# Local attention of layer 3: the division by the row sums moved behind the weighing of the values

## The diff under test

Probabilities stay unscaled. The weighing swaps its two sides, so that the output has rows on the partitions: for each head and window 64x64, laid out by pairs of windows. VectorE inverts the sums of a pair of blocks in four pieces of 64 partitions and multiplies the output by them while it takes it out of PSUM, into a new buffer `own`. TensorE then turns the result back in four transposes, through the two banks that the probabilities are turned in, and ScalarE copies it to `otok`. The orders of slots 34 to 56 are other strings. The new functions:

```diff
@@ -2281,11 +2281,22 @@
     NP3, NT3 = 3, 3
     TURN, WEIGH = 2, 3
     S, PT, O = (0, 1), (2, 3), 4
-    scores, negmax, exps, inverted, scaled, turned, pT_ready, av, o_out = (note(n) for n in (
-        "scores", "negmax", "exps", "inverted", "scaled", "turned", "pT_ready", "av", "o_out"))
+    scores, negmax, exps, inverted, divided, turned, copied, av = (note(n) for n in (
+        "scores", "negmax", "exps", "inverted", "divided", "turned", "copied", "av"))
     left, ready = before.left.seen_by("l3_layer"), before.lane
     prob = m.core[:, 0:NP3 * L].rearrange("p (s n) -> p s n", s=NP3)
     pT = m.core[:, NP3 * L:(NP3 + NT3) * L].rearrange("p (s n) -> p s n", s=NT3)
+    own = m.core[:, (NP3 + NT3) * L:(NP3 + NT3 + 2) * L].rearrange("p (s n) -> p s n", s=2)
+
+    def turn_of(u):
+
+        return u + (0 if u < 4 else (u - 2) // 2)
+
+    def back_of(c):
+
+        return 3 * c + 4 if c < 3 else 11
+
+    turns = U + 4
...
@@ -2299,6 +2310,15 @@
         return v[:, n // 2, LHD * (2 * c + e):LHD * (2 * c + e + 1)]
 
     def tensor(pe):
+        def turn_back(c):
+            at = back_of(c)
+            pe.wait_ge(divided, c + 1)
+            pe.wait_ge(copied, at - 1)
+            for t in range(NT):
+                ins = nc.tensor.transpose(m.ps[:, PT[at % 2], t * P:(t + 1) * P], own[:, c % 2, t * P:(t + 1) * P],
+                                          m.weight["ident"])
+            ins.then_inc(turned, 1)
+
         for i in range(U + WEIGH):
             yield i
             if i < U:
@@ -2325,95 +2345,119 @@
                 ins.then_inc(scores, 1)
             if TURN <= i < U + TURN:
                 u = i - TURN
-                pe.wait_ge(scaled, u + 1)
+                at = turn_of(u)
+                pe.wait_ge(exps, 4 * (u + 1))
                 if u == 0:
                     left(pe, "turn banks")
-                if u >= 2:
-                    pe.wait_ge(pT_ready, u - 1)
+                if at >= 2:
+                    pe.wait_ge(copied, at - 1)
                 for r in range(4):
-                    ins = nc.tensor.transpose(m.ps[:, PT[u % 2], r * P:(r + 1) * P], prob[:, u % NP3, r * P:(r + 1) * P],
+                    ins = nc.tensor.transpose(m.ps[:, PT[at % 2], r * P:(r + 1) * P], prob[:, u % NP3, r * P:(r + 1) * P],
                                               m.weight["ident"])
                 ins.then_inc(turned, 1)
             if i >= WEIGH:
                 u = i - WEIGH
                 c, half = units[u]
-                pe.wait_ge(pT_ready, u + 1)
+                pe.wait_ge(copied, turn_of(u) + 1)
                 if u == 0:
                     before.pre(pe)
                     before.core(pe)
                 if half == 0 and c >= 1:
-                    pe.wait_ge(o_out, c)
-                for r in range(4):
-                    n = 4 * half + r
-                    for e in range(2):
-                        ins = nc.tensor.matmul(m.ps[64 * e:64 * e + 64, O, n * WIN:(n + 1) * WIN], value(n, c, e),
-                                               pT[:, u % NT3, r * P + 64 * e:r * P + 64 * e + 64], start=True, stop=True)
+                    pe.wait_ge(divided, c)
+                for t, e in ((0, 0), (0, 1), (1, 0), (1, 1)):
+                    at = (2 * half + t) * P + LHD * e
+                    for j in range(2):
+                        r = 2 * t + j
+                        ins = nc.tensor.matmul(m.ps[64 * j:64 * j + 64, O, at:at + LHD],
+                                               pT[:, u % NT3, r * P + 64 * e:r * P + 64 * e + 64],
+                                               value(4 * half + r, c, e), start=True, stop=True)
                 ins.then_inc(av, 1)
+                if half == 0 and c >= 1:
+                    yield i + 0.7
+                    turn_back(c - 1)
+        yield U + WEIGH + 0.7
+        turn_back(3)
 
     def scalar(act):
-        for i in range(U + TURN):
-            yield i + 0.6
+        for i in range(U + TURN + 3):
+            if i < U + TURN:
+                yield i + 0.6
             if i < U:
                 act.wait_ge(negmax, i + 1)
                 if i == 0:
                     left(act, "probabilities")
+                if i % 2 == 0:
+                    left(act, f"sums {i // 2}")
                 if i >= NP3:
-                    act.wait_ge(turned, i - NP3 + 1)
+                    act.wait_ge(turned, turn_of(i - NP3) + 1)
                 for r in range(4):
                     nc.scalar.activation(prob[:, i % NP3, r * P:(r + 1) * P], bank(m, S[i % 2])[:, r * P:(r + 1) * P],
                                          ACT.Exp, bias=m.nm[:, 4 * i + r:4 * i + r + 1],
                                          accum_out=m.sums[:, 4 * i + r:4 * i + r + 1]).then_inc(exps, 1)
-            if i >= TURN:
+            if i >= 6 and i % 2 == 0:
+                c = (i - 6) // 2
+                yield i + 0.65
+                at = back_of(c)
+                act.wait_ge(turned, at + 1)
+                if c == 0:
+                    before.read(act)
+                nc.scalar.copy(a.otok[:, c, :], bank(m, PT[at % 2])).then_inc(copied, 1)
+            if TURN <= i < U + TURN:
                 u = i - TURN
-                act.wait_ge(turned, u + 1)
+                at = turn_of(u)
+                act.wait_ge(turned, at + 1)
                 if u == 0:
                     left(act, "turned")
                 if u >= NT3:
                     act.wait_ge(av, u - NT3 + 1)
-                nc.scalar.copy(pT[:, u % NT3, :], bank(m, PT[u % 2])).then_inc(pT_ready, 1)
+                nc.scalar.copy(pT[:, u % NT3, :], bank(m, PT[at % 2])).then_inc(copied, 1)
 
     def vector(dve):
         for i in range(U + WEIGH):
-            yield i + 0.3
             if i < U:
+                yield i + 0.3
                 dve.wait_ge(scores, i + 1)
                 nc.vector.tensor_reduce(m.nm[:, 4 * i:4 * i + 4], blocks(bank(m, S[i % 2])), AX.X, ALU.max,
                                         negate=True).then_inc(negmax, 1)
-            if 1 <= i <= U:
-                u = i - 1
-                dve.wait_ge(exps, 4 * i)
-                nc.vector.reciprocal(m.rsum[:, 4 * u:4 * u + 4], m.sums[:, 4 * u:4 * u + 4]).then_inc(inverted, 1)
-                dve.wait_ge(inverted, i)
-                p = blocks(prob[:, u % NP3, :])
-                nc.vector.tensor_tensor(p, p, m.rsum[:, 4 * u:4 * u + 4].unsqueeze(2).to_broadcast([P, 4, P]),
-                                        ALU.mult).then_inc(scaled, 1)
-            if i >= WEIGH:
-                u = i - WEIGH
-                c, half = units[u]
-                if half == 1:
-                    dve.wait_ge(av, u + 1)
-                    if c == 0:
-                        before.read(dve)
-                    nc.vector.tensor_copy(a.otok[:, c, :], bank(m, O)).then_inc(o_out, 1)
+            if i >= WEIGH and units[i - WEIGH][1] == 1:
+                yield i + 0.5
+                c = units[i - WEIGH][0]
+                inv = m.rsum[:, 8 * c:8 * c + 8]
+                dve.wait_ge(av, 2 * c + 2)
+                dve.wait_ge(exps, 8 * c + 8)
+                for e in range(2):
+                    for j in range(2):
+                        ins = nc.vector.reciprocal(m.rsum[64 * j:64 * j + 64, 8 * c + e:8 * c + 8:2],
+                                                   m.sums[64 * e:64 * e + 64, 8 * c + j:8 * c + 8:2])
+                ins.then_inc(inverted, 1)
+                if c == 0:
+                    left(dve, "own")
+                if c >= 2:
+                    dve.wait_ge(turned, back_of(c - 2) + 1)
+                dve.wait_ge(inverted, c + 1)
+                nc.vector.tensor_tensor(own[:, c % 2, :].rearrange("p (n d) -> p n d", d=LHD),
+                                        bank(m, O).rearrange("p (n d) -> p n d", d=LHD),
+                                        inv.unsqueeze(2).to_broadcast([P, 2 * NT, LHD]), ALU.mult).then_inc(divided, 1)
 
     def done(eng):
-        eng.wait_ge(o_out, 4)
+        eng.wait_ge(copied, turns)
 
     def exps_all(eng):
         eng.wait_ge(exps, 4 * U)
 
-    def turned_all(eng):
-        eng.wait_ge(turned, U)
-        eng.wait_ge(inverted, U)
-
-    def pT_all(eng):
-        eng.wait_ge(pT_ready, U)
+    def probs_turned(eng):
+        eng.wait_ge(turned, turn_of(U - 1) + 1)
+
+    def sums_read(c):
+        return lambda eng: eng.wait_ge(inverted, c + 1)
 
     def weighed_all(eng):
         eng.wait_ge(av, U)
 
-    leaves = Left("l3_layer", done, **{"score banks": exps_all, "probabilities": turned_all, "turn banks": pT_all,
-                                       "turned": weighed_all})
+    leaves = Left("l3_layer", done, **{"score banks": exps_all, "probabilities": probs_turned, "turn banks": done,
+                                       "turned": weighed_all, "own": done})
+    for c in range(4):
+        leaves.parts[f"sums {c}"] = sums_read(c)
```

(103 more changed lines are left out.)

160 lines of the change are left out of this document (49 added, 111 removed), and 8 rows, old and new, of the table SLOT_ORDERS.

## The computation

```python
h = shift_token(x)
qkv = h @ wqkv
q, k, v = jnp.split(qkv, 3, axis=-1)
...
q = l2norm(q) * qs
k = l2norm(k) * ksc
q, k = rotary_xpos(q, k)
o = local_attention(q, k, v)
...
def local_attention(q, k, v):
    ...
    sim = jnp.einsum('bhwid,bhwjd->bhwij', bq, bk)
    ...
    sim = jnp.where(mask, -jnp.finfo(sim.dtype).max, sim)
    attn = jax.nn.softmax(sim, axis=-1)
    out = jnp.einsum('bhwij,bhwjd->bhwid', attn, bv)
```

## Baseline

| what | us |
|---|---|
| median of 3 runs | 3129.53 |
| lowest and highest | 3119.51, 3137.19 |
| span of the profiled execution | 3123.3 |
| TensorE busy over the span | 2749.7 (88%) |
| VectorE busy | 2224.2 (71%) |
| ScalarE busy | 1703.5 (55%) |
| GpSimd busy | 794.2 (25%) |

### Its profile

The page is one execution under the profiler, slowest core; times in us unless marked ns, Lnnn a source line. Parts: engine busy times, 40 slices in busy tenths (PEclk is TensorE's granted clock), DMA queues, the critical chain, the costliest instruction groups (busy, mean ns, idle before and its releaser), DMA issues.

```text
span 3123.3 us, 66472 instructions
## 1 busy us (share of the span) xinstructions
PE 2749.7 (88%) x25741; PEld 1757.8 (56%) x25741; DVE 2224.2 (71%) x5316; ACT 1703.5 (55%) x4158; POOL 794.2 (25%) x809
## 2 busy tenths in 40 slices
...
DMA packets 134803, 159.51 MB, mean 51 GB/s; under 512 B 82901, under 2 KB 109781, under 8 KB 132954
## 3 DMA queue, kind: packets, MB, share of 16 engines
q1 hardware_dynamic: 131962, 150.08, 15.7%
...
## 4 chain that ended last, share of the span: by engine, by line
PE 47%; DVE 24%; ACT 10%; issue 8%; POOL 4%; DMA 3%; SPq 0%; DVEq 0%; POOLq 0%; ACTq 0%; another core or an unknown queue 0%
DVE nm L1221 5%; PE ps L1180 3%; PE ps L1955 3%; PE ps L1121 3%; PE ps L1157 3%; PE ps L565 3%; ACT hand L529 3%; PE ps L2157 3%; PE ps L418 2%; PE ps L2323 2%; PE ps L642 2%; DVE pre L2243 2%; PE ps L297 2%; PE ps L263 2%; PE ps L1551 1%
## 5 line engine op out<-in xcount | busy, mean ns | idle before, releaser
L1221 DVE TENSOR_REDUCE nm<-ps 128x2 f32<-128x256 f32 (+2 forms) x704 | 424.5, 637 | 87.1 <-PE ps L1121 50.1
L1270 ACT ACTIVATE core<-ps 128x512 f32<-128x512 f32 x672 | 359.1, 590 | 93.9 <-PE ps L1162 59.1
L359 POOL TENSOR_TENSOR rstd<-ve,weights 128x4 f32<-128x4 f32 x80 | 83.2, 1040 | 941.7 <-DVE ve L336 878.5
L2229 POOL TENSOR_TENSOR pre<-pre,sin 128x512 f32<-128x512 f32 x128 | 234.8, 1854 | 226.3 <-ACT pre L2200 199.6
L1121 PE MATMUL ps<-hand 128*128 128x128 bf16 (+4 forms) x1024 | 246.2, 315 | 44.0 <-DVE nm L1221 39.2
L529 ACT COPY hand<-ps 64x512 bf16<-64x512 bf16 x336 | 195.2, 581 | 126.7 <-PE ps L565 77.6
L1157 PE MATMUL ps<-hand 128*128 128x128 bf16 (+4 forms) x1024 | 223.0, 305 | 14.6 <-ACT hand L529 9.2
L2363 ACT ACTIVATE core<-ps,nm 128x128 f32<-128x128 f32 x512 | 182.5, 381 | 62.8 <-DVE nm L2380 62.0
L2234 POOL TENSOR_TENSOR ss<-ss,weights 128x16 f32<-128x16 f32 x64 | 195.9, 3061 | 71.0 <-DVE ss L2249 69.2
L2157 PE MATMUL ps<-weights,pre 128*128 128x512 f32 x384 | 203.2, 632 | 7.6 <-ACT pre L2203 4.5
L263 PE MATMUL ps<-identb 128*128 128x256 bf16 x1180 | 182.3, 283 | 18.3 <-PEq L3008 14.0
...
## 6 DMA issues: line engine op xcount, KB each, us to landing
...
core<-shear SPq DMA_DIRECT2D x128, 64.0 KB, 2.2
...
```

Of the source, the lines that this page charges most:

```text
L1221: nc.vector.tensor_reduce(nm_of(unit), src, AX.X, ALU.max, negate=True).then_inc(negmax, 1)
L1270: nc.scalar.activation(prob8[:, i % PROBS, 0:w], m.ps[:, RING[at % NR], 0:w], ACT.Exp).then_inc(ring_out, 1)
L2229: ins = nc.gpsimd.tensor_tensor(o[:, :, :, z:z + hl], x[:, :, :, y0:y0 + hl], sn[:, t, :, z:z + hl].unsqueeze(2).to_broadcast([P, 2, LH, h ...
```

## Measured

The edit cost 1.1% of the run time.

The changed kernel takes 3161.4 us (median of 4 runs, 3151.9 to 3167.2) against 3128.4 us for the kernel before, run beside it (3119.5 to 3137.2). The ratio is 1.0107, 95% interval 1.0077 to 1.0138: slower by 33 us.

What follows compares the result with a forecast made beforehand. VectorE's order of work was taken to mostly set the pace, TensorE close behind. Per slot, 2.5 us gained less about 1 us given back, over 16 slots, made -24 us: 3106 us, range 3072 to 3145.

Steps and rivals of the forecast that it cites:

- VectorE's order of work mostly sets the pace: In the sixteen local-attention slots, VectorE's named lines hold 46.8% of the chain of waits, TensorE's 16.7%.
- the whole share of VectorE shrink by a tenth: In each local-attention slot, VectorE's half of the chain shrinks by a tenth, which gives 2.5 us.
- TensorE's and ScalarE's added work costs about 1 us a slot, 16 us: Per local-attention slot, sixteen transposes (+2.6 us) and four ScalarE copies (+2.5 us) give back about 1 us through the chain.
- The count of work: Busy time per local-attention slot: VectorE net about -4.4 us, TensorE +2.6 us, ScalarE +2.5 us.
- its rival, that TensorE is already the limit: In local-attention slots TensorE's 2.6 us add in full: +42 us, 3171 us, about 3150 half hidden; slower: chance 0.20.
- the new orders can move either outcome by some 10 us: The changed orders of slots 34 to 56 can shift the forecast or its rival by some 10 us.
- the longer end is a matter of 1.2 us after the last block: At each local-attention slot's end, turn and copy are added, about 1.2 us.

## Afterwards

### Why the prediction was wrong

The forecast was 3106 us, faster by 24 us; it took 3161 us, slower by 33. Below, "the new end" is what the change adds behind the weighing: four inversions and a dividing eviction on VectorE, four transposes on TensorE and a copy by ScalarE for each pair of blocks. "Fourteen slots" are fourteen of the sixteen local-attention slots, measured in the trace from first row maximum to first row maximum. The loss was put together step by step, each step one kernel:

| step | us, median | change | fourteen slots, us |
|---|---|---|---|
| kernel before | 3128 | | 721.7 |
| no inversion and scaling of probabilities, weighing with swapped sides | 3116 | -12 | 704.5 |
| new orders, same work | 3138 | +22 | 726.9 |
| inversions in pieces, division, copy by ScalarE | 3147 | +9 | 735.3 |
| sixteen transposes a slot: the changed kernel | 3161 | +14 | 747.5 |

The steps of -12 and +22 us are clear of noise; at +14 the two intervals just touch, and +9 is within the noise.

**The main cause** is that TensorE, which is busy 93% of these slots and issues in a fixed order, got more work and lost no wait. Its work grew by 1.9 us a slot, and its idle time stayed at 3.5 us a slot, though VectorE has 4.1 us less to do. Relieving VectorE was worth 12 us: without the inversion and scaling and without the new end, with the orders of before, the kernel took 3116 us. The new end took more than that back. Put in by hand into the orders of before it costs 47 us (3163 us), and with the orders made for it 45 us (3161 us). Over fourteen slots the kernels of 3116 and 3161 us differ by 43.0 us, of which 26.3 us are more work on TensorE (busy 672.6 and 698.9 us) and 16.7 us more waits of TensorE (idle 31.9 and 48.6 us). Of its waits over 0.15 us, those in the attention's pieces grew from 7 to 16 us and those in the neighbours' pieces from 23 to 32 us. The transposes as work alone, without the new end's hand-overs, cost 13 us on top of the relieved VectorE (3126 against 3113 us).

How the rest divides between orders and new end depends on which is put in first. At identical computation, with the plain eviction in place of the new end, the new strings of slots 34 to 56 cost 22 us (3138 against 3116 us), nearly all of it TensorE waiting for the neighbours' pieces in its queue (idle 31.9 and 54.9 us in fourteen slots). This is a price in that setting, where the strings' places for the transposes are empty, and not a loss that other strings are known to save: with the new end, the old strings fitted by hand were no better (3163 and 3179 us). Whether strings exist that carry the new end without waits is open.

**That VectorE's order of work mostly sets the pace: wrong.** This is the step on which the gain hung. It was read from the chain of waits over 100 us, two slots, where VectorE held over half (54.8%, 46.8% by the lines named). Over fourteen slots it holds 32.6%, and TensorE 41.0%. A third in place of a half would still have given 1.7 us a slot, so the second fault weighs more: the forecast let the whole share of VectorE shrink by a tenth, whichever lines fell away. Of those that did, the scaling and its inversion hold 18.9 us of the chain in fourteen slots, 1.3 us a slot, and the eviction was replaced by a dividing one of about the same length. The forecast had 4.4 us less on VectorE give 2.5 us a slot, 40 us in all. The kernel before with scaling and inversion left out, VectorE relieved by 7.1 us a slot, took 15 us less by its median (3113 us; 22 us by the ratio), 1.2 us a slot; at that rate, 0.17 us for each microsecond, 4.1 us give 0.7 us a slot, or 11 us. The relief became idle time of VectorE: in the changed kernel its row maxima waited 29.3 us for scores in seven slots, before 15.2 us.

**That TensorE's and ScalarE's added work costs about 1 us a slot, 16 us: right in size.** The kernel before with sixteen more transposes a slot took 12 us more (3141 us), and the changed kernel without its sixteen took 14 us less (3147 us). ScalarE's part was not measured alone. The count of work was near too: VectorE -4.1 us a slot where -4.4 was forecast, TensorE +1.9 for +2.6, ScalarE +1.9 for +2.5. What the forecast made its rival, that TensorE is already the limit and all 2.6 us add in full, 42 us, did not occur: about half of the added work hides in gaps. That the measured time lies between that rival's 3150 and 3171 us is luck, since its transposes made 12 to 14 of the 33 us.

**That the new orders can move either outcome by some 10 us: mis-sized, as far as it was measured.** They moved it by 22 us at identical work, in the same kind of slots.

**That the longer end is a matter of 1.2 us after the last block: missing from the sum.** It was named and given no term. Turn and copy took 0.6 us each, as was said. But at one slot's end the whole way from the first inversion to the finished copy took 3.7 us over three engines, where one copy of 0.68 us on VectorE had done: inversions of 0.72 us and 1.1 us of places in the queues come on top. The inversions, the division and the copy without any transposes took 9 us, within the noise of two kernels (3147 against 3138 us). Running the inversions before the wait for the weighing took 13 us less than the changed kernel by the medians, within the intervals of each other, and did not shorten the way from the last weighing to the last copy (5.4 and 5.6 us). So that the length of this way costs the time is not shown; that the new end as a whole costs 45 to 47 us is.

The steps don't simply add up, since the 14 and 9 us were measured with the new strings. Even their plain sum without the orders, -12 +14 +9, is about +11 us, and the one kernel that has the new end with the old strings took 35 us more than the kernel before.
